# One of 32 score additions per head made by a TensorE matmul, and attention steps set further apart

## What was changed

In every head, chunk 22 is no longer added by GpSimd. A DMA brings the 64 first scores and the 64 second scores into one slot of `sp_sb`, and TensorE multiplies them by a constant 128 x 128 selection, built once by GpSimd, into PSUM banks 2 and 3. ScalarE reads these sums from PSUM and writes the exponential into the ring's SBUF slot; VectorE's multiply swaps its operands accordingly. TensorE does this after chunk 16 of the same head (18 in the first). The semaphore counts are adapted. Apart from that, steps that one engine takes after another move to later chunks.

```diff
+PE_CH, PE_AT = 22, (18, 16)
+ADDS = 2 * CH - 1
-RQ_AT, RQ_OUT = 9, 11
+RQ_AT, RQ_OUT = 9, 13
 Q_AT, QK_AT, VW_AT, PT_AT, Y_AT = 0, 3, 7, 11, 13
-QS_AT, EXP_AT, VS_AT, PTS_AT = 2, 8, 10, 13
-MASK_AT, NORM_AT, RES_AT = 5, 10, 15
+QS_AT, EXP_AT, VS_AT, PTS_AT = 4, 9, 11, 14
+MASK_AT, NORM_AT, RES_AT = 6, 11, 15
-EZ_AT, Z_AT, Z_OUT_AT, Z_STORE_AT, Z_LOAD_AT, S0_AT, S0_OUT_AT = 20, 1, 3, 12, 17, (24, 25), (27, 28)
+EZ_AT, Z_AT, Z_OUT_AT, Z_STORE_AT, Z_LOAD_AT, S0_AT, S0_OUT_AT = 20, 1, 5, 12, 17, (23, 24), (27, 28)
+        def summed(eng, h, c):
+            if c == PE_CH:
+                eng.wait_ge(s.sum_ready, h + 1)
+            else:
+                eng.wait_ge(s.dp_ready, h * ADDS + c + 1 - (c > PE_CH))
+        sel = p128_sb[:, C128["CriT"]:C128["end"]]
...
+            def both_scores(h):
+                summed(sp, h, PE_CH - NS)
+                sp.wait_ge(s.s0_out, 2 * h + 2)
+                slot = PE_CH % NS
+                sp.dma_start(sp_sb[0:NK, slot], s0r[0:128:2, h % 2]).then_inc(s.pair_in, 16)
+                sp.dma_start(sp_sb[NK:128, slot], s1d.rearrange("a p n -> (a p) n")[h * NK:(h + 1) * NK, 0:WIDE]).then_inc(s.pair_in, 16)
...
-                    spread(h, c)
+                    if c == PE_CH:
+                        both_scores(h)
+                    else:
+                        spread(h, c)
...
             for h in range(H):
                 for c in range(2 * CH):
-                    add(h, c)
+                    if c != PE_CH:
+                        add(h, c)
...
             def exps(h, c):
-                act.wait_ge(s.dp_ready, NS + nth(h, c))
+                summed(act, h, c)
+                g = 2 * (h * 2 * CH + c)
                 for a, (lo, hi) in enumerate(SPLIT):
-                    act.wait_ge(s.w_ready, 2 * (h * 2 * CH + c) + a + 2 * ND - 1)
-                    nc.scalar.activation(ps[:, a, 0:hi - lo], d_sb[:, c % ND, lo:hi], ACT.Exp,
-                                         bias=eps_sb[:, 2:3]).then_inc(s.e_ready, 1)
+                    if c == PE_CH:
+                        nc.scalar.activation(d_sb[:, c % ND, lo:hi], ps[:, 2 + a, 0:hi - lo], ACT.Exp,
+                                             bias=eps_sb[:, 2:3]).then_inc(s.e_ready, 1)
+                    else:
+                        act.wait_ge(s.w_ready, g + a + 2 * ND - (3 if c == PE_CH + 1 else 1))
+                        nc.scalar.activation(ps[:, a, 0:hi - lo], d_sb[:, c % ND, lo:hi], ACT.Exp,
+                                             bias=eps_sb[:, 2:3]).then_inc(s.e_ready, 1)
...
+                    sums, exps = d_sb[:, c % ND, lo:hi], ps[:, a, 0:hi - lo]
+                    if c == PE_CH:
+                        sums, exps = ps[:, 2 + a, 0:hi - lo], sums
+                    nc.vector.scalar_tensor_tensor(w_sb[:, c % NW, lo:hi], sums, 0.0, exps, ALU.is_ge, ALU.mult).then_inc(s.w_ready, 1)
...
+            def sums(h):
+                if h == 0:
+                    pe.wait_ge(s.sel_ready, 1)
+                pe.wait_ge(s.pair_in, 32 * (h + 1))
+                if h < H - 1:
+                    pe.wait_ge(s.next_done, NEXT_STEPS * (h + 1) + 13)
+                for a, (lo, hi) in enumerate(SPLIT):
+                    last = mm(ps[:, 2 + a, 0:hi - lo], sel, sp_sb[:, PE_CH % NS, lo:hi], start=True, stop=True)
+                last.then_inc(s.sum_ready, 1)
...
+                    if c == PE_AT[h > 0]:
+                        sums(h)
```

More of the change, by code:

```diff
@@ L119 @@
 s1_stored settled even_ready
-sp0 sp1 sp2 sp3 sp4 sp5 sp6 sp7 dp_ready e_ready w_ready w_used acc0_done acc_read
+sp0 sp1 sp2 sp3 sp4 sp5 sp6 sp7 dp_ready pair_in sel_ready sum_ready e_ready w_ready w_used acc0_done acc_read
 tab0 tab1 tab2 tab3 tab4 tab5 tab6 tab7
@@ L278, in settle @@
             eng.sem_inc(s.settled, 1)
-        def nth(h, c):
-            return h * 2 * CH + c + 1
+        def summed(eng, h, c):
[4 more added lines that the diff above has]
+        sel = p128_sb[:, C128["CriT"]:C128["end"]]
         firw = part(s0t[:], [128, NEARS, 2, D], stage=1)
@@ L337, in spread @@
             def spread(h, c):
-                sp.wait_ge(s.dp_ready, nth(h, c))
+                if h or c >= NS:
+                    summed(sp, *((h, c - NS) if c >= NS else (h - 1, c - NS + 2 * CH)))
                 if c == 0 and h % 2 == 0:
@@ L487, in _ @@
             nc.gpsimd.memset(s1f[:, :, FLAT:WIDE], 0.0).then_inc(s.even_ready, 1)
-            pool.sem_inc(s.dp_ready, NS)
             nc.gpsimd.memset(rqa[:], 1.0)
@@ L500, in _ @@
             nc.gpsimd.tensor_copy(firw[0:D, 0, 0], fir_sb[0:D, PAIRS + 1 + D:PAIRS + 1 + 2 * D]).then_inc(s.fir_w, 1)
+            pool.wait_ge(s.ssm_wc, 1)
+            pl(nc.gpsimd.tensor_copy(sel[0:NK].rearrange("p (i j) -> p i j", j=2), ident[0:NK, 0:NK].unsqueeze(2).broadcast_to([NK, NK, 2])))
+            pl(nc.gpsimd.tensor_copy(sel[NK:128].rearrange("p (i j) -> p i j", j=2),
+                                     ident[NK:128, NK + 2 * PE_CH:NK + 2 * PE_CH + 2].unsqueeze(1).broadcast_to([NK, NK, 2])))
+            pool.sem_inc(s.sel_ready, 1)
             def add(h, c):
-                pool.wait_ge(sp_in[c % NS], 16 * (h * (2 * CH // NS) + c // NS + 1))
+                per_head, so_far = (len([x for x in range(c % NS, end, NS) if x != PE_CH]) for end in (2 * CH, c + 1))
+                pool.wait_ge(sp_in[c % NS], 16 * (h * per_head + so_far))
                 pool.wait_ge(s.w_ready, 2 * (h * 2 * CH + c) + 2)
@@ L622, in first_out @@
                 if half == 0 and h > 1:
-                    act.wait_ge(s.dp_ready, NS + (h - 1) * 2 * CH)
+                    act.wait_ge(s.dp_ready, (h - 1) * ADDS)
                 lo, hi = SPLIT[half]
@@ L1050, in weigh @@
                     dve.wait_ge(s.e_ready, 2 * (h * 2 * CH + c) + a + 1)
-                    nc.vector.scalar_tensor_tensor(w_sb[:, c % NW, lo:hi], d_sb[:, c % ND, lo:hi], 0.0, ps[:, a, 0:hi - lo],
-                                                   ALU.is_ge, ALU.mult).then_inc(s.w_ready, 1)
+                    sums, exps = d_sb[:, c % ND, lo:hi], ps[:, a, 0:hi - lo]
+                    if c == PE_CH:
+                        sums, exps = ps[:, 2 + a, 0:hi - lo], sums
+                    nc.vector.scalar_tensor_tensor(w_sb[:, c % NW, lo:hi], sums, 0.0, exps, ALU.is_ge, ALU.mult).then_inc(s.w_ready, 1)
             def normed_kv(h):
```

## The computation

```python
q = (x @ Wq_pk).reshape(b, n, 2, HEADS, 32).transpose(2, 0, 1, 3, 4)
sim = einsum('pbnhd,pkhd->pbnhk', q, pk_keys)
scores, idx = top_k(sim, 16)                      # per half
index = idx[0][..., :, None] + 64 * idx[1][..., None, :]
score = scores[0][..., :, None] + scores[1][..., None, :]
final_scores, pk_idx = top_k(score, 16)           # of the 256 sums
kv_scores = softmax(final_scores)
k = einsum('bnhk,bnhkd->bnhd', kv_scores, keys_table[ind])
v = einsum('bnhk,bnhkd->bnhd', kv_scores, values_table[ind])
attn = softmax(where(causal, einsum('bihd,bjhd->bhij', q2, k), neg))
out = einsum('bhij,bjhd->bhid', attn, v) ... @ Wo
```

## Where the time went without the edit

| | before |
|---|---|
| median of 3 runs | 548.89 us (545.92 to 551.27) |
| profiled execution: time, span | 551.81 us, 550.0 us |
| PE busy | 531.1 us (97%) |
| VectorE busy | 428.9 us (78%) |
| ScalarE busy | 380.0 us (69%) |
| GpSimd busy | 446.6 us (81%) |
| TensorE clock granted, mean | 0.975 |
| DMA | 125.79 MB, 229 GB/s over the span |

### Its profile

How to read it: one execution, slowest core, us unless ns; L and a number is a source line. 1 busy time by engine, 2 the same in 40 slices (tenths; PEclk the granted TensorE clock), 3 DMA queues, 4 the chain that set the end, 5 groups by cost and what they waited for, 6 DMA issues and landing times.

```text
span 550.0 us, 8491 instructions
## 1 busy us (share of the span) xinstructions
PE 531.1 (97%) x2104; PEld 311.8 (57%) x2104; DVE 428.9 (78%) x1552; ACT 380.0 (69%) x876; POOL 446.6 (81%) x350
## 2 busy tenths in 40 slices
PE   4999799999999999999999999999999999999997
PEld 3547455555555556555655565656555655566543
DVE  3357778978988998899889989998987867775234
ACT  3325566878787778778878696878787878754162
POOL 5821598999999999999999999999999999930000
PEclk9995689999999999999999999999999999999999
DMA  8001987899888989999989889998998888400000
GB/s 245 1 2 37 329 274 254 258 320 307 302 275 272 291 299 284 325 308 318 309 278 309 280 278 291 298 288 273 284 318 280 283 263 277 122 2 2 0 1 14
DMA packets 50017, 125.79 MB, mean 229 GB/s; under 512 B 5760, under 2 KB 6480, under 8 KB 49968
## 3 DMA queue, kind: packets, MB, share of 16 engines
q1 hardware_dynamic: 49680, 124.96, 70.8%
q10 hardware_dynamic: 288, 0.30, 0.2%
HBM read 123.43 MB, written 1.80 MB: 228 GB/s over the span
## 4 chain that ended last, share of the span: by engine, by line
PE 77%; DVE 13%; ACT 5%; issue 3%; POOL 1%; DMA 1%; SPq 0%; DVEq 0%; ACTq 0%; POOLq 0%
PE ps L1451 52%; DVE rings L1051 6%; PE ps L1569 3%; PE ps L1362 2%; ACT ps L706 2%; PE ps L1292 2%; PE ps L1488 1%; PE ps L1485 1%; PE ps L1497 1%; PE ps L1598 1%; PE ps L1467 1%; PE ps L1399 1%; PE ps L1643 1%; PE ps L1518 1%; PE ps L1606 1%
## 5 line engine op out<-in xcount | busy, mean ns | idle before, releaser
L507 POOL TENSOR_TENSOR rings<-sp_sb,s0t 128x770 f32<-128x770 f32 x256 | 420.6, 1690 | 20.5 <-ACT s0t L625 17.0
L1451 PE MATMUL ps<-rings,tab_sb 128*128 128x384 f32 (+1 forms) x1024 | 362.6, 499 | 4.7 <-issue 3.1
L706 ACT ACTIVATE ps<-rings,eps_sb 128x384 f32<-128x384 f32 (+1 forms) x512 | 278.6, 576 | 85.1 <-DVE rings L1051 76.0
L1051 DVE SCALAR_TENSOR_TENSOR rings<-rings,ps 128x384 f32<-128x384 f32 (+1 forms) x512 | 260.6, 550 | 54.1 <-ACT ps L706 46.9
L1451 PEld LDWEIGHTS ps<-rings,tab_sb 128*128 128x128 f32 x1024 | 183.8, 191 | 140.7 <-DVE rings L1051 37.6
L943 DVE MATCH_REPLACE8 zbc<-zbc,kv 128x64 f32<-128x64 f32 x96 | 19.2, 209 | 0.0
L1362 PE MATMUL ps<-m_sb,x 64*128 64x256 f32 x48 | 17.7, 517 | 0.1
L939 DVE MAX8 zbc<-kv 128x8 f32<-128x64 f32 x96 | 15.9, 212 | 2.4 <-ACT kv L595 2.2
L773 ACT ACTIVATE sp_sb<-ps,bn 128x386 f32<-128x386 f32 x16 | 10.4, 670 | 8.5 <-PE ps L1598 5.2
L947 DVE MAX8 zbc<-zbc 128x8 f32<-128x64 f32 x98 | 16.2, 213 | 0.0
L1569 PE MATMUL ps<-s0t 128*128 128x386 f32 x44 | 16.1, 501 | 0.0
(11 more groups left out here) (305 smaller groups left out, 543.4 us busy)
## 6 DMA issues: line engine op xcount, KB each, us to landing
sp_sb<-s1d SPq DMA_DIRECT2D x256, 385.0 KB, 4.6
tab_sb<-in_table SPq DMA_DIRECT2D x64, 256.0 KB, 5.0
zbc<-zd SPq DMA_DIRECT2D x8, 384.5 KB, 6.0
s1d<-s0t SPq DMA_DIRECT2D x4, 385.0 KB, 5.5
s0t<-in_moe_w SPq DMA_DIRECT2D x5, 256.0 KB, 4.9
zbc<-in_pkw SPq DMA_DIRECT2D x1, 256.0 KB, 4.0
wqo_sb<-in_wqo SPq DMA_DIRECT2D x1, 256.0 KB, 4.2
const_sb<-in_const ACTq DMA_DIRECT2D x1, 224.5 KB, 3.6
```

The costliest lines, as they stand in the source:

```text
L507: tt(d_sb[:, c % ND], sp_sb[:, c % NS], s0r[:, h % 2], ALU.add).then_inc(s.dp_ready, 1)
L706: nc.scalar.activation(ps[:, a, 0:hi - lo], d_sb[:, c % ND, lo:hi], ACT.Exp, bias=eps_sb[:, 2:3]).then_inc(s.e_ready, 1)
L1051: nc.vector.scalar_tensor_tensor(w_sb[:, c % NW, lo:hi], d_sb[:, c % ND, lo:hi], 0.0, ps[:, a, 0:hi - lo], ALU.is_ge, ALU.mult).then_inc(s ...
L1451: last = mm(ps[:, 4 + a, 0:hi - lo], tab_sb[:, c // GRP, c % GRP], w_sb[:, c % NW, lo:hi], start=(c == 0), stop=(c == 2 * CH - 1))
```

## On the chip

Slower: a run takes 3.2% more time than it did.

The changed kernel takes 566.38 us (median of 4 runs, 565.05 to 571.31) against 549.59 us: a ratio of 1.0316, 95% interval 1.0269 to 1.0362. The forecast was 541.3 us. The profiled execution took 566.07 us, its span is 564.3 us.

What follows compares the result with a forecast made beforehand. The prediction took GpSimd as the bound, only just, with the loop of ScalarE and VectorE close behind. It summed 548.9 - 7.6 = 541.3 us, counting the later attention steps as nothing; range 533 to 551.

Steps and rivals of the forecast that it cites:

- The prediction's first step: First to last head: GpSimd just binds; one add fewer per head gains at most 13.2 us, of which 7.6 us is saved.
- the 7.6 us that ScalarE waited for them: ScalarE's waiting for GpSimd's sums over 420 us, claimed to be saved in full when sums arrive earlier.
- the loop of ScalarE and VectorE: Exponential into two PSUM banks, mask and multiply out; claimed to set the pace past 7.6 us, the other 5.6 becoming GpSimd waiting.
- TensorE's four extra passes: Matmul passes added per head, 1.56 us, 12.5 us in all; most claimed to hide in TensorE's waits for VectorE.
- the 12.5 us that the prediction priced: Total of TensorE's extra matmul passes at 1.56 us per head, of which some may show.
- The later attention steps: Steps moved to later chunks: remove small waits, put the mask beside other VectorE work; counted as nothing.
- The way named to the other side: TensorE is the real bound; stall and passes cost 20 us against at most 13.2 won: about 556 us; slower, chance 0.15.
- The stall of 0.94 us per head: Selection matmul waits in order behind VectorE's last step of the next head's preparation, 0.94 us, and a new transfer.

## Review

### Why the prediction was wrong

The change made the kernel 16.8 us slower, 566.38 against 549.59 us. The main cause: it relieves GpSimd, which was not what held the kernel back, and lengthens every head but the first, by TensorE's new matmuls and by the moved steps. A head (32 chunks, each passed from GpSimd's add to ScalarE's exponential, VectorE's multiply and TensorE) took 52.53 us before and takes 54.41 after, in the mean of heads 2 to 5. With the sums on TensorE alone it took 53.55 us and the kernel 559.47, with the moved steps alone 53.95 and 558.36, the kernels each against 550.47. The two losses of time, 9.0 and 7.9 us, come to about the whole, but not place by place: in a head 1.0 and 1.4 us stand against 1.9, and in the profile of the moved steps alone 3.7 us of the loss lie behind the heads, where TensorE's clock fell.

1. The prediction's first step: the kernel is bound by GpSimd, and earlier sums save the 7.6 us that ScalarE waited for them. This step failed, and it carried the sum. With the add of chunk 22 simply left out and nothing in its place, the kernel took 551.54 against 550.74 us (ratio 1.0005, interval 0.998 to 1.0031); ScalarE then waited 8.5 us for GpSimd, not none, and GpSimd waited 12.5 us for VectorE where it had waited 3.2. GpSimd was busy 50.00 of 50 us because 32 adds of 1.64 us come to the same 52.5 us that a head takes without one of them. The prediction put the loop of ScalarE and VectorE just behind GpSimd; something as slow as GpSimd was already there, most likely this loop, in which VectorE waited 43.0 us for ScalarE and only 4.1 us for TensorE. The Trainium skill, Perfetto Trace Analysis, "Identifying the Most-Contended Engine", takes the engine of highest occupancy (TensorE judged by other measures) as the one to optimise first; here relieving it gave nothing, and the measurement decides.

2. TensorE's four extra passes, priced at 1.56 us per head, mostly hide, since the sums are made six chunks before use. The size was right (1.46 us), the hiding was not. What is late is not chunk 22 but the attention's second key scores, three chunks behind in TensorE's order. With the old steps, VectorE's mask at chunk 21 waited for them, and the distance there grew from 2.66 to 3.69 us in the mean. With the selection matmuls cut to 2 columns the time fell from 559.47 to 553.09 us: 6.4 of the 12.5 us that the prediction priced were on the path.

3. The later attention steps remove small waits and count as nothing. In heads 2 to 5 they cost 1.4 us each. The old places let an extra of ScalarE run beside an extra of VectorE; the new ones set them one after the other. The exponentials at chunk 9 instead of 8 stretched chunks 7 to 9 from 5.33 to 5.98 us; with them put back (the other steps still moved) these took 5.30 us and the kernel 554.64 instead of 558.36, though part of that difference is the clock behind the heads. Around the masks, at 6 and 22 now beside other work of VectorE, and ScalarE's copy of the queries, every second head at 20 instead of 18, the distances grew too: chunks 20 to 22 went from 5.47 to 6.27 us, while chunk 18 gave back 0.27. In the full change the later mask no longer waits for the delayed key scores (6.00 us there, 6.51 with the old steps). TensorE's lateness shows at the end of a head instead, where VectorE waits for the residual and the next keys: chunks 30, 31 and 0 take 6.28 us instead of 5.41.

4. The way named to the other side, the selection matmuls in TensorE's order, at 556 us, was right in kind for one half. The stall of 0.94 us per head in it did not appear: ahead of the selection matmuls TensorE's weight loads stood idle 2.5 us in all, over eight heads. This way took TensorE for the pacing engine. The runs show TensorE's lateness reaching the time only at a few steps where VectorE waits for it, the mask with the old steps, the residual and the next keys with the new ones; of the 1.46 us per head 1.0 came through with the old steps.

What stays open: how much of the pace before the change was TensorE's. The chain that ended last ran 77% through it, and by the 1.46 us added and the 1.0 us that came through it had only some 0.4 us per head to spare ahead of the mask; no kernel with less work on TensorE than before was tried. Further, 3.9 of the 14.3 us between the two profiles lie behind the chunks. About 2.9 of them come with TensorE's clock, which fell to its lower level in the last 16 us (last section). Profiles of four of the seven other kernel variants, the one before among them, show no such fall, and whether the change brings it on was not tried. Also not tried was each moved step by itself.

### What to carry to other kernels

An engine that is busy all the time is not thereby the bound, as others may run at the same pace. If its neighbours wait mostly for each other, a kernel with a piece of that engine's work left out tells what relief is worth, before the work is moved. In a chain of in-order engines, work added to one delays what stands behind it in that engine's order; look for the next step of another engine that waits for it, not for the added result's own use. Steps placed between chunks should be judged by which two engines' extras run at the same time; a chunk later can turn an overlap into two waits.

### What the runs showed of the hardware

Where the steps between the chunks are short, VectorE and ScalarE hand a chunk back and forth in 1.34 us although neither works more than 1.09 us on it: ScalarE's two exponentials take 1.09 us, and chunk after chunk it then idles 0.25 us until VectorE has freed the bank for the next.

Taking the sums from PSUM and writing the exponential to SBUF cost nothing by itself: 1.03 to 1.06 us for the two exponentials and 1.01 to 1.02 us for the two multiplies of chunk 22, against 1.09 and 1.02 us for the other chunks.

TensorE's clock fell late in the profile after, in windows of the last layers (stretch, length, busy us of PE, PEld, DVE, ACT, POOL, clock, DMA):

```profile
545.00:550.00 5.00, 5.00 (x20) 3.17 (x19) 1.01 (x2) 2.97 (x6) 0.00 (x0) 0.86 0.00 0
550.00:555.00 5.00, 5.00 (x9) 2.40 (x9) 3.07 (x6) 1.60 (x3) 0.00 (x0) 0.50 0.00 0
555.00:560.00 5.00, 5.00 (x16) 1.85 (x15) 1.66 (x3) 1.09 (x2) 0.00 (x0) 0.96 0.00 0
```

A granted 0.50 is the lower of its two levels, 1.2 GHz. Eight matmuls of 386 columns took 5.29 us there and 1.56 + 1.54 us at full clock before. From VectorE's first step on the last head's keys to the end it is 64.1 us after and 61.2 before. The eight profiles fall into three groups by this: 61.2 us in the four without a fall, 62.5 in two with a shorter one (both kernels with sums on TensorE and the old steps), 64.1 in the change and in the moved steps alone. What TensorE did ahead of it does not tell them apart: from 540 to 545 us it was busy 4.41 of 5 us in the profile after, and 4.42 in the window that answers to it before (528.7 to 533.7 us), where the clock then held.
